# Group means behind the next block's first product, block 0's outer rows kept without alpha, block 1 served ahead of unit 2's outer products

**Profiler page.** The page is one execution under the profiler, slowest core; times in us unless marked ns, Lnnn a source line. Parts: engine busy times, 40 slices in busy tenths (PEclk is TensorE's granted clock), DMA queues, the critical chain, the costliest instruction groups (busy, mean ns, idle before and its releaser), DMA issues. The chain is left out here.

```text
span 836.6 us, 11808 instructions
## 1 busy us (share of the span) xinstructions
PE 778.7 (93%) x4702; PEld 458.6 (55%) x4702; DVE 771.0 (92%) x892; ACT 563.1 (67%) x653; POOL 55.9 (7%) x73
## 2 busy tenths in 40 slices
PE   0297999999999999999999999999999999999998
PEld 0153555555555555555555555555555555555554
DVE  7997999999999999999999999999999999999834
ACT  6877957576785757678575767857576775755322
POOL 1000000000000000000000000000000000000000
PEclk9997999999999999999999999999999999999999
DMA  6423686766768777676867767686776768755555
GB/s 266 154 78 103 185 228 178 192 204 183 215 187 218 190 189 204 185 215 184 231 180 186 208 185 213 183 227 160 211 207 186 213 183 230 184 111 128 148 132 177
DMA packets 24087, 155.66 MB, mean 186 GB/s; under 512 B 2784, under 2 KB 3296, under 8 KB 20064
## 3 DMA queue, kind: packets, MB, share of 16 engines
q0 software_dynamic: 8928, 49.78, 33.4%
q1 hardware_dynamic: 15104, 105.13, 33.3%
HBM read 103.52 MB, written 51.38 MB: 185 GB/s over the span
## 5 line engine op out<-in xcount | busy, mean ns | idle before, releaser
L908 PE MATMUL PS<-Z,filt 128*128 128x392 f16 (+1 forms) x4608 | 765.7, 328 | 4.1 <-DVE QD L734 3.2
L908 PEld LDWEIGHTS PS<-Z,filt 128*128 128x128 f16 x4608 | 448.3, 98 | 313.1 <-issue 4.8
L483 ACT ACTIVATE Y<-PS,bias,alpha 128x784 f32<-128x784 f32 x63 | 62.8, 997 | 120.8 <-PE PS L908 120.8
L419 ACT ACTIVATE Z<-U,scale 128x1568 f16<-128x1568 f32 (+1 forms) x48 | 96.0, 2009 | 52.2 <-DVE scale L625 43.2
L700 DVE SCALAR_TENSOR_TENSOR Z<-U,scale,Z 128x1568 f16<-128x1568 f32 (+1 forms) x48 | 111.6, 2353 | 0.9 <-ACT Z L419 0.9
L313 POOL DMA_DIRECT2D Y<-x x62 | 53.8, 868 | 762.6 <-ACT Y L483 751.0
L372 ACT ACTIVATE unread<-X,neg_mean 128x3136 f32<-128x3136 f32 x32 | 93.1, 2909 | 1.0
L354 ACT ACTIVATE X<-X 128x3136 f32<-128x3136 f32 x30 | 84.1, 2805 | 0.0
L731 DVE TENSOR_TENSOR PS_sum<-M,PS 128x784 f32<-128x784 f32 x64 | 61.7, 963 | 19.2 <-PE PS L908 18.2
L467 ACT ACTIVATE Y<-Y,bias,alpha 128x784 f32<-128x784 f32 x64 | 66.0, 1031 | 13.9 <-DVE Y L744 9.7
L734 DVE TENSOR_TENSOR QD<-M,PS 128x784 f32<-128x784 f32 x64 | 61.5, 961 | 0.0
(11 more groups left out here) (99 smaller groups left out, 372.4 us busy)
## 6 DMA issues: line engine op xcount, KB each, us to landing
X<-x SPq DMA_DIRECT2D x31, 1568.0 KB, 7.5
Y<-x POOLq DMA_DIRECT2D x62, 784.0 KB, 7.0
out<-Y SPq DMA_DIRECT2D x62, 784.0 KB, 3.3
Z<-w SPq DMA_DIRECT2D x3, 768.0 KB, 11.4
X<-x SPq DMA_DIRECT2D x2, 784.0 KB, 5.0
out<-Y SPq DMA_DIRECT2D x3, 392.0 KB, 2.6
out<-Y SPq DMA_DIRECT2D x2, 196.0 KB, 2.3
bias<-b SPq DMA_DIRECT2D x1, 1.0 KB, 12.4
```

Source lines behind the costliest of these rows:

```text
L419: act.activation(z_rows(slot, 0, h, places), source, ACT.Copy, scale=factor[:, u // 2 % 2, h:h + 1]).then_inc(done, 1)
L483: ins = act.activation(Y[:, k % YSLOTS, 0:TILE:TILE - 1], PS[:, B_Y0:B_Y3 + 1, 0:NPOS], ACT.Relu, bias=bias[:, c:c + 1], scale=alpha[:, :])
L908: ins = pe.matmul(PS[:, bank, at:at + e - a], filt[:, i, kw, half, c * P:(c + 1) * P], Z[:, slot, part, half, PLACE[i], a:e], start=fresh ...
```

**Timings so far.**

| what | value |
|---|---|
| median of 3 runs | 838.2 us (838.07 to 838.28) |
| the profiled execution's own time | 838.32 us |
| its span | 836.6 us, granted TensorE clock 0.993 |
| TensorE matmul busy | 778.7 us (93%) |
| VectorE busy | 771.0 us (92%) |
| ScalarE busy | 563.1 us (67%) |
| 200 to 400 us: TensorE / VectorE / ScalarE busy | 195.80 / 192.82 / 139.10 us |
| 60 to 80 us: TensorE busy, granted clock | 14.78 us of 20, 0.85 |
| 80 to 100 us: TensorE busy, granted clock | 20.00 us of 20, 0.89 |

**Reference program.**

```python
def _threshold(w):
    return 0.7 * jnp.mean(jnp.abs(w))
def _compute_alpha(w):
    t = _threshold(w)
    kept = jnp.where(w > t, w, 0.0) + jnp.where(w < -t, w, 0.0)
    kept_abs = jnp.abs(kept)
    n = jnp.sum((kept_abs > 0).astype(w.dtype))
    return jnp.sum(kept_abs) / n
def _ternary(w):
    t = _threshold(w)
    return jnp.sign(jnp.sign(w + t) + jnp.sign(w - t))

w_q = _compute_alpha(W) * _ternary(W)
# _gn: group norm, 32 groups of 8 channels, eps 1e-5, mean and variance per image
y = jax.lax.conv_general_dilated(_gn(x), w_q, window_strides=(1, 1), padding='SAME',
                                 dimension_numbers=('NHWC', 'HWIO', 'NHWC'))
return x + jax.nn.relu(y + b)
```

**Modification.** The group mean of image i+1 is summed on TensorE inside inner(4i), behind product 3, where it stood inside outer(4i-2), between products 0 and 5. ScalarE's order in the loop over the units is different for even units: edges ahead of the high inner rows, the high outer rows and the outer relu ahead of the squares. The group's mean on ScalarE comes behind the inner relu. Odd units from 5 on hand their four inner products over in one instruction on each side instead of two. A scale takes four steps on VectorE instead of five. At the start block 0's outer rows are copied from PSUM as they are (keep_rows), and alpha, bias and relu are applied to all four rows together later (relu_first); block 1 is served ahead of unit 2's outer products; the sum of the excess and the count of the kept weights are made per third of the weights, the count later in ScalarE's order; TensorE sums the totals behind inner(2). The first two copies of M31 wait for U's products and no longer for the second unit's low outer rows, as the last of the first products lies in Y and not in M31. The placeholder matmuls read filter 0 and not zeros.

```diff
@@ -176,8 +183,11 @@
+        PAIRWISE = 3
         def inner_turn(u):
-            return 3 * (u // 2) + 2 + 2 * (u % 2)
+            return u + 3 + (u >= PAIRWISE)
         def m2_bank(k):
...
-                    act.activation(w_abs[:, k], w_raw[:, k], ACT.Abs, accum_out=w_sum[:, k:k + 1]
+                    act.activation(w_abs[k], w_raw[k], ACT.Abs, accum_out=w_sum[:, k:k + 1]
                                    ).then_inc(abs_made, 1)
             def signs(k):
                 act.wait_ge(abs_made, k + 1)
-                act.activation(w_raw[:, k], w_raw[:, k], ACT.Sign).then_inc(sign_made, 1)
+                act.activation(w_raw[k], w_raw[k], ACT.Sign).then_inc(sign_made, 1)
             def sum_excess():
-                act.wait_ge(ter_made, KH)
-                w_flat = w_abs.rearrange("p k n -> p (k n)")
-                act.activation(w_flat, w_flat, ACT.Relu, bias=neg_thr[:, :], accum_out=totals[:, 0:1]
-                               ).then_inc(excess_made, 1)
+                for k in range(KH):
+                    act.wait_ge(ter_made, KH)
+                    act.wait_ge(lo_out_made, HALVES)
+                    act.activation(w_over[k], w_abs[k], ACT.Relu, bias=neg_thr[:, :], accum_out=totals[:, k, 0:1]
+                                   ).then_inc(excess_made, 1)
             def count_kept():
-                w_flat = w_abs.rearrange("p k n -> p (k n)")
-                act.wait_ge(excess_made, 1)
-                act.activation(w_flat, w_flat, ACT.Sign, accum_out=totals[:, 1:2]).then_inc(excess_made, 1)
+                for k in range(KH):
+                    act.wait_ge(excess_made, k + 1)
+                    act.activation(w_over[k], w_over[k], ACT.Sign, accum_out=totals[:, k, 1:2]).then_inc(excess_made, 1)
             def channel_sum(u):
                 h, slot = u % HALVES, x_slot(u)
...
@@ -424,8 +434,8 @@
                 if u // 2 >= ZSLOTS:
                     act.wait_ge(m24_done, 4 * (u // 2 - ZSLOTS) + 4)
                 else:
-                    act.wait_ge(excess_made, 2)
-                if u % 2 == 0:
+                    act.wait_ge(excess_made, 2 * KH if u % 2 else KH)
+                if u != PAIRWISE:
                     act.wait_ge(u_in_made, inner_turn(u))
                     high(u, INNER, U[:, INNER], scale, hi_in_made)
                     return
...
@@ -456,7 +466,7 @@
                 if k >= 2:
                     act.wait_ge(qd_made, k - 1)
                 else:
-                    act.wait_ge(lo_out_made, 2)
+                    act.wait_ge(u_in_made, 3)
                 act.activation(M31[:, k % 2], PS[:, B_M31:B_M31 + 2, 0:NPOS], ACT.Copy
                                ).then_inc(m31_copied, 1)
...
@@ -483,6 +493,17 @@
                 ins = act.activation(Y[:, k % YSLOTS, 0:TILE:TILE - 1], PS[:, B_Y0:B_Y3 + 1, 0:NPOS], ACT.Relu,
                                      bias=bias[:, c:c + 1], scale=alpha[:, :])
                 ins.then_inc(outer_relu_made if k >= SUM_DVE else relu_made, 1)
+            def keep_rows():
+                act.wait_ge(m05_done, 1)
+                act.activation(Y[:, 0, 0:TILE:TILE - 1], PS[:, B_Y0:B_Y3 + 1, 0:NPOS], ACT.Copy).then_inc(rows_kept, 1)
+            def relu_first():
+                rows = Y[:, 0].rearrange("p r e -> p (r e)")
+                act.wait_ge(rows_kept, 1)
+                act.wait_ge(y12_made, 1)
+                act.activation(rows, rows, ACT.Relu, bias=bias[:, 0:1], scale=alpha[:, :]).then_inc(relu_made, 1)
             def sum_and_mean(u):
...
@@ -505,23 +526,23 @@
             sum_and_mean(3)
             copy_m31(0)
             channel_squares(2)
+            group_mean(1)
             channel_squares(3)
-            group_mean(1)
             spreads(1)
+            copy_m31(1)
             sum_excess()
-            copy_m31(1)
             deviation(1)
+            edges(2)
+            keep_rows()
+            high_inner(2)
+            outer_scale(1)
+            copy_m31(2)
             count_kept()
-            edges(2)
-            high_inner(2)
+            high_outer(2)
             act.wait_ge(b_loaded, 16)
             act.wait_ge(alpha_step, 3)
-            relu_inner(0)
-            relu_outer(0)
-            outer_scale(1)
-            high_outer(2)
+            relu_first()
             sum_and_mean(4)
-            copy_m31(2)
             relu_inner(1)
             channel_squares(4)
...
@@ -531,20 +552,30 @@
                 if even:
                     deviation(u // 2)
                 relu_outer(2 * u - 5)
-                high_inner(u)
-                edges(u)
                 if even:
+                    edges(u)
+                    high_inner(u)
                     outer_scale(u // 2)
+                else:
+                    high_inner(u)
+                    edges(u)
                 relu_inner(2 * u - 4)
                 copy_m31(2 * u - 3)
                 if ahead < UNITS:
                     sum_and_mean(ahead)
-                    channel_squares(ahead)
-                relu_outer(2 * u - 4)
-                high_outer(u)
+                if even:
+                    high_outer(u)
+                    relu_outer(2 * u - 4)
+                    if ahead < UNITS:
+                        channel_squares(ahead)
+                else:
+                    if ahead < UNITS:
+                        channel_squares(ahead)
+                    relu_outer(2 * u - 4)
+                    high_outer(u)
+                relu_inner(2 * u - 3)
                 if not even and ahead < UNITS:
                     group_mean(ahead // 2)
-                relu_inner(2 * u - 3)
                 copy_m31(2 * u - 2)
                 if not even and ahead < UNITS:
                     spreads(ahead // 2)
...
@@ -605,24 +636,22 @@
             def scale_step(i, n):
-                at, par = 4 * i, i % 2
+                at, par = 3 * i, i % 2
                 if n == 0:
                     dve.wait_ge(std_made, i + 1)
                     dve.reciprocal(inv0[:, :], std[:, :]).then_inc(stat_step, 1)
                 elif n == 1:
                     dve.wait_ge(stat_step, at + 1)
-                    dve.tensor_tensor(corr[:, :], inv0[:, :], inv0[:, :], ALU.mult).then_inc(stat_step, 1)
+                    dve.scalar_tensor_tensor(corr[:, :], PS[:, B_STATS, VAR_AT:VAR_AT + HALVES], EPS, inv0[:, :],
+                                             ALU.add, ALU.mult).then_inc(stat_step, 1)
                 elif n == 2:
                     dve.wait_ge(stat_step, at + 2)
-                    dve.scalar_tensor_tensor(corr2[:, :], PS[:, B_STATS, VAR_AT:VAR_AT + HALVES], EPS, corr[:, :],
-                                             ALU.add, ALU.mult).then_inc(stat_step, 1)
-                elif n == 3:
+                    dve.scalar_tensor_tensor(corr2[:, :], corr[:, :], -0.5 * SPLIT_SCALE, inv0[:, :],
+                                             ALU.mult, ALU.mult).then_inc(stat_step, 1)
+                else:
                     dve.wait_ge(stat_step, at + 3)
-                    dve.tensor_scalar(corr[:, :], corr2[:, :], -0.5 * SPLIT_SCALE, 1.5 * SPLIT_SCALE,
-                                      ALU.mult, ALU.add).then_inc(stat_step, 1)
-                else:
-                    dve.wait_ge(stat_step, at + 4)
-                    dve.tensor_tensor(scale[:, par, :], corr[:, :], inv0[:, :], ALU.mult).then_inc(scale_made, 1)
+                    dve.scalar_tensor_tensor(scale[:, par, :], corr2[:, :], 1.5 * SPLIT_SCALE, inv0[:, :],
+                                             ALU.add, ALU.mult).then_inc(scale_made, 1)
...
@@ -738,14 +767,14 @@
                     dve.wait_ge(stored[slot], 16 * (k // YSLOTS))
                 dve.wait_ge(ps_made, k + 1)
                 dve.tensor_tensor(Y[:, slot, 2], s, p, ALU.subtract)
-                if image is not None:
-                    scale_step(image, 4)
                 dve.wait_ge(qd_made, k + 1)
                 dve.scalar_tensor_tensor(Y[:, slot, 1], q, -0.5, d,
                                          ALU.mult, ALU.add).then_inc(y12_made, 1)
                 y0, y3 = B_Y0, B_Y3
                 if k == BLOCKS - 1:
                     y0, y3 = B_M31, B_M31 + 1
+                elif k == 1:
+                    dve.wait_ge(rows_kept, 1)
                 elif k:
                     dve.wait_ge(relu_made, k)
                 else:
...
@@ -833,12 +862,10 @@
             serve(0)
             inner_products(2)
-            for n in range(2, 5):
-                scale_step(1, n)
+            serve(1, 1)
             outer_products(2)
             low_inner(2)
             make_alpha()
-            serve(1)
             for u in range(3, UNITS):
                 low_outer(u - 1)
...
@@ -928,26 +955,28 @@
                 if k == 1:
                     group_mean(1)
                 if k % 4 == 0:
-                    pe.wait_ge(lo_in_made, inner_turn(k // 2 + 1) - 1)
```

(57 more changed lines are left out.)

**Forecast.** From 100 us on TensorE was taken to bound the kernel, with VectorE and ScalarE setting it a wait. 838.2 less 13.6 us for the mean's waits and 5 us at the start gave 819.6 us, range 815.5 to 826.

**After the run.** The kernel now needs 2.9% less time.

| | before | changed |
|---|---|---|
| median of four executions | 838.16 us (838.07 to 838.28) | 813.45 us (813.37 to 813.68) |
| ratio | | 0.9706, 95% interval 0.9689 to 0.9722 |
| span of the profiled execution | 836.6 us | 811.8 us |
| 200 to 400 us: TensorE / VectorE / ScalarE busy | 195.80 / 192.82 / 139.10 us | 200.00 / 199.06 / 144.26 us |
| one image, mean to mean on TensorE | 48.83 us | 47.52 us |

A forecast was written before the change was run, and what follows sets the result against it.

The forecast's parts named there:

- The loop of VectorE and ScalarE sets the period; moving the mean frees nothing by itself: Per image: VectorE and ScalarE loop about 1 us longer than TensorE's work; moving the mean helps only if that loop shortens.
- TensorE runs without the wait: 13 waits of 1.05 us, 13.6 us gone: At the group mean on TensorE: the waits for neg_mean vanish, 13 of 1.05 us, saving 13.6 us.
- Whether VectorE could follow: Even units: outer relu and high outer rows ahead of the squares should end both VectorE waits, so the loop shortens.
- two waits of VectorE for ScalarE: From 200 to 780 us VectorE waits 7.3 us for the outer relu and 4.9 us for the high outer rows.
- One scale step fewer and whole inner products in odd units give VectorE some tenths more: VectorE's work: one scale step fewer, and undivided inner products in odd units, gain it some tenths.
- The start saves 5 us: At the start: earlier first copy, shorter waits for totals and QD, less low clock; 5 us saved of about 9.
- Block 1's first product: At the start: ScalarE's first copy no longer waits for VectorE's last low product, so block 1 starts about 0.9 us sooner.
- The new wait for the late count: At the start: the count of kept weights comes later, so a new wait of some 2 us is likely.
- VectorE's chain would then hold TensorE: At the start, after the likely new wait for the count: VectorE's chain holds TensorE; no separate size given.
- The way to slower, odd units handing over their inner products at once: Odd units: TensorE waits at the first inner product, 1.5 us per image over 15 images, 842 us; chance of slower 0.03.

The follow-up runs named there:

- run 24: Not a run label: in "it had run 24 and 96 matmuls" run is a verb; in the kernel before, TensorE took 5.78 and 18.84 us for these matmuls.

**Why the prediction was right in kind and too small.**

The main cause of the measured 24.7 us is ScalarE's order in even units. **With that order alone in the kernel before, the time went from 838.45 to 821.15 us, and an image from 48.83 to 47.52 us.** The other 7.9 us arose in the first 100 us. The moved mean gave nothing per image.

- *The loop of VectorE and ScalarE sets the period; moving the mean frees nothing by itself.* Right. With the mean alone moved the kernel took 836.59 us and TensorE stalled 1.16 us per image for QD, a result of VectorE, instead of 1.04 us for neg_mean. With the mean put back in the changed kernel, images still took 47.52 us; the move counts at one mean, at 92.5 us, where TensorE would wait 2.77 us (818.13 against 813.45 us).
- *TensorE runs without the wait: 13 waits of 1.05 us, 13.6 us gone.* **This term was mis-sized.** A stall cost 1.3 us, and 13 of them 16.9 us. The prediction added up the idle times as the waits view gives them. But a matmul's row is about 0.327 us long and the next follows after 0.164 us when they are back to back, so a stall lets the second half of the last matmul, 0.16 us, pass uncovered and still counts it as busy; and the first matmul behind the stalled mean came 0.10 us later. With the edges alone moved the stall was 0.49 us and the image 48.28 - 47.52 = 0.76 us longer: again 0.27 us more than the idle time. The Trainium skill, page "TensorE: Matmul & The Clock Gate", section "Single matmul latency", gives (398 + N) / 2.4 ns for one matmul at the full clock, an estimate of 329 ns at 392 columns. Its section "Back-to-back issue gap" gives N / 2.4 + 2.5 ns between starts, an estimate of 166 ns. By the two the uncovered part is about 0.16 us, and the trace agrees: mean 327 ns and spacing 164 ns.
- *Whether VectorE could follow.* The prediction counted two waits of VectorE for ScalarE, 1.1 us per image, which is less than the 1.3 us that were gained. There was a third, of 0.51 us, named in the profile as a wait for VectorE's own line: the rows that VectorE makes for product 0 waited for ScalarE's edges. The edges ahead of the high inner rows alone brought 7.3 us (838.35 to 831.03 us); the prediction did not speak of them at all. The outer relu and the high outer rows ahead of the squares, which it did name, brought the other 9.9 us (831.03 to 821.15 us). The Trainium skill, page "Perfetto Trace Analysis", section "Identifying Dependency Chains", advises to look at the semaphores that an instruction waits on, as one may wait for several engines; here this one does, and its three waits in the code would have shown it.
- *One scale step fewer and whole inner products in odd units give VectorE some tenths more.* They do only where ScalarE's old order holds: with it put back in the changed kernel an image took 48.17 us, against 48.83 us before. With the new order alone, and neither of the two, it took 47.52 us, as in the changed kernel.
- *The start saves 5 us.* **The step that missed most beside the stall's price: it was 7.9 us.** Block 1's first product came 1.28 us earlier, where 0.9 was expected. The new wait for the late count was foreseen (1.38 us, expected 2). That VectorE's chain would then hold TensorE was right too: in the changed kernel the weight load of a product waits 0.41 us for QD and the product begins at 85.49 us, 0.06 us behind it. With ScalarE's old order put back the start ran at full clock throughout, TensorE waited 1.71 us for the same QD, and the next mean came only 0.2 us earlier (93.18 against 93.38 us). What the 5 us lacked is how late TensorE was before. VectorE had this QD 5.8 us earlier than in the kernel before (85.43 against 91.22 us), but there TensorE began the product only at 93.12 us, 1.9 us after its input. After its waits of 2.03 and 3.19 us it had run 24 and 96 matmuls in 5.78 and 18.84 us, where 0.164 us from one to the next makes 4.1 and 15.9 us. So 5.8 us of VectorE's and 1.8 us of TensorE's own lateness were gained at this product, and 0.24 us behind it, where the mean no longer stands between two products. Serving block 1 late again in the changed kernel cost 2.8 us (816.23 us), as the same product then began at 88.32 us.
- *The way to slower, odd units handing over their inner products at once.* VectorE does wait for it now, 8 times for 4.1 us in 560 us, but this never reached TensorE.

Sum as it came: 838.2 - 16.9 - 7.9 = 813.4 us, against 838.2 - 13.6 - 5 = 819.6 us. Of the 1.9 us by which the kernel with the mean alone moved was faster, 1.5 us come from the start, where 96 matmuls took 17.33 us and not 18.84 us because fewer of them ran at the low clock; the two programs are the same there, so that is not a share of the move. How the remaining 5 us of the start divide between the earlier first copy, the later count and the totals' place was not tested.

**What to carry to other kernels.**

When TensorE stalls once per turn for a small input, add up first what its suppliers wait for each other in that turn. Here VectorE waited 0.67, 0.51 and 0.45 us per image for ScalarE, together more than the 1.3 us that TensorE lost, so moving the consumer only moved the stall. The gain lay in the order of the supplier that had time to spare (ScalarE, busy 139.10 of 200 us): what another engine waits for goes ahead of what is needed later, the edges ahead of the high inner rows, the outer relu and the high outer rows ahead of the squares. Price a stall by comparing the distance between two equal points of the program with the same stretch free of stalls, not by the idle time in the waits view. And price a start by the engine that ends it, at the product where the two meet: what that engine gains, and how late the other one stood there before.

**What the runs showed of the hardware.**

- A TensorE stall costs more than its idle time: +0.27 us where the small f32 matmul waits (stalls of 1.04 and 0.49 us), +0.17 us where a product waits (48.85 - 47.52 = 1.33 us for a stall of 1.16 us).
- VectorE was busy 199.06 us of 200 beside TensorE at 200.00 of 200. Two engines that feed each other could both be all but full, which I hadn't thought likely with waits between them.
- After a wait of 3.23 us for QD the 12 matmuls behind it took 3.77 us at a granted clock of 0.50. In the changed kernel a wait of 1.38 us, with the small totals behind it, was also followed by 0.50: the weight loads stand 0.32 us apart from 74.32 to about 77.2 us.
- The same wait is not always followed by the low clock. With ScalarE's old order put back in the changed kernel a wait of 1.79 us for the totals was followed by 1.00. A wait of 2.03 us for the totals, at the same place of the same program, was followed by 24 matmuls in 5.78 us in the kernel before and in 4.10 us in the kernel with the mean alone moved.
